# Top-64 cross attention in a two-layer decoder: mask, tables and certificate in a PSUM bank, an accumulating mean, and one PSUM buffer for the scores

## The edit

One half of `wide[1]`, a PSUM buffer of 1024 columns, no longer takes scores. It holds the mask of the candidates, copies of the two tables `ranks` and `places`, a rounding constant and the certificate `b_right`. All scores go through `wide[0]`: TensorE makes the scores of a pair's second tile after ScalarE has copied the first, and ScalarE's two copies of a slot lie between its other work. The first threshold is now the mean of the second to fourth largest of the 16 blocks, by one accumulating pass per tile, and fills one entry of the list instead of five. Half the count and its rounding become one operation with a table that is shifted to match.

```diff
@@ -60,9 +60,11 @@
 SUNK = 2.0 ** 100
 RANK = K_TOP - 7
 ROUNDS = 4
-OVER = 5
+OVER = 1
 LIST = OVER + 8 * ROUNDS
 OUTSIDE = float(SC - K_TOP - 1 - K_TOP)
+FLOOR_AT = float((SC - K_TOP - 1 - K_TOP) // 2)
+HALVED = 0.5 - 0.25 / (OUTSIDE + 7.0)
 
 
 def decoder(nc, t):
@@ -189,21 +191,24 @@
         b_pT = yT
         b_o = y[:].rearrange("p t d -> p (t d)")
         b_cand = b.take(2, NBLK * 8)
-        b_mask = b.take(2, NBLK * 8)
         b_list = b.take(2, LIST)
         b_hit = b.take(2, LIST)
-        b_sum3 = b.take(2)
+        b_part48 = b.take(2, NBLK * 3)
         b_c0 = b.take(2)
         b_neg = b.take(4, 2)
         b_edge = b.take(2, 2, 9)
         b_near = b.take(2, 9)
         b_cnt = b.take(2, 2)
-        b_half = b.take(2)
         b_pos = b.take(2)
         b_cut = b.take(2, 2)
         b_sum = b.take(2, 2)
-        b_right = b.take(2)
         b_bad = b.take(2)
+
+        b_mask = half(1, 0)[:, 0:2 * NBLK * 8].rearrange("p (k n) -> p k n", k=2)
+        b_ranks = half(1, 0)[:, 384:384 + LIST]
+        b_places = half(1, 0)[:, 448:457]
+        b_round = half(1, 0)[:, 460:462]
+        b_right = half(1, 0)[:, 464:466]
         b_all = b.take(4, 2)
         b_den = b.take(2)
         b_r = b.take(2)
@@ -557,9 +562,9 @@
                 u, qt = j // 2 % 2, 2 * (j % 2)
                 if qt == 0 and k == 0:
                     pe.wait_ge(sem(f"b_head{u}_loaded"), i * HEAD_DMAS + HEAD_DMAS * (1 + j // 4))
-                wait(pe, "b_s_copied", i * 8 + (2 * j + k - 1))
+                wait(pe, "b_s_copied", i * 8 + (2 * j + k))
                 for hh in range(2):
-                    last = nc.tensor.matmul(wide[k][:, 512 * hh:512 * hh + 512],
+                    last = nc.tensor.matmul(wide[0][:, 512 * hh:512 * hh + 512],
                                             b_q[:, u, (qt + k) * P:(qt + k + 1) * P],
                                             b_k[:, u, 512 * hh:512 * hh + 512], start=True, stop=True)
                 last.then_inc(sem("b_scores"), 1)
@@ -588,15 +593,16 @@
                                             start=(kt == 0), stop=(kt == CTB - 1))
                 last.then_inc(sem("b_o_ps"), 1)
 
-            def b_slot(i, j, more=True):
+            def b_slot(i, j, left=PAIRS):
 
                 two, three = back(i, j, 2), back(i, j, 3)
-                if more:
-                    for k in range(2):
-                        b_scores(i, j + 1, k)
+                if left > 1:
+                    b_scores(i, j + 1, 1)
                 if three:
                     b_turn(*three, 1)
                     b_attend(*three, 0)
+                if left > 2:
+                    b_scores(i, j + 2, 0)
                 if two and not (isinstance(i, int) and i * 4 + j - 2 >= PAIRS):
                     b_turn(*two, 0)
                 if three:
@@ -604,15 +610,16 @@
 
             for k in range(2):
                 b_scores(0, 0, k)
+            b_scores(0, 1, 0)
             for j in range(4):
                 b_slot(0, j)
             with pe.Fori(1, PAIRS // 4 - 1) as i:
                 for j in range(4):
                     b_slot(i, j)
             for j in range(4):
-                b_slot(PAIRS // 4 - 1, j, more=j < 3)
+                b_slot(PAIRS // 4 - 1, j, left=4 - j)
             for j in range(3):
-                b_slot(PAIRS // 4, j, more=False)
+                b_slot(PAIRS // 4, j, left=0)
             pe.wait_ge(sem("b_bad"), 1)
             pe.wait_ge(sem("b_out"), PAIRS)
             nc.tensor.matmul(bank[0][:, 0:2], ones[:], b_bad, start=True, stop=True).then_inc(sem("b_bad_ps"), 1)
@@ -968,7 +975,7 @@
 
                 act.wait_ge(sem("b_scores"), i * 8 + (2 * j + k + 1))
                 wait(act, "b_weights", i * 8 + (2 * j + k - 7))
-                nc.scalar.activation(b_x[:, (2 * j + k) % 8, :], wide[k][:], ACT.Copy).then_inc(sem("b_s_copied"), 1)
+                nc.scalar.activation(b_x[:, (2 * j + k) % 8, :], wide[0][:], ACT.Copy).then_inc(sem("b_s_copied"), 1)
 
             def b_signs(i, j, k):
 
@@ -1002,10 +1009,9 @@
                 two, three = back(i, j, 2), back(i, j, 3)
                 if isinstance(i, int) and i * 4 + j - 2 >= PAIRS:
                     two = None
-                if more:
-                    for k in range(2):
+                for k in range(2):
+                    if more:
                         b_copy(i, j + 1, k)
-                for k in range(2):
                     if three:
                         b_weights(*three, k)
                     if two:
@@ -1381,15 +1387,15 @@
             def b_rounds(i, j, there):
 
                 ranked = b_cand.rearrange("p k (n r) -> p k n r", r=8)
-                after(max(there))
+                guess, above, cut, found = [0, 0], [0, 0], [0, 0], [0, 0]
+                for k in range(2):
+                    after(there[k])
+                    guess[k] = stepped(nc.vector.tensor_scalar(b_part48[:, k, :].rearrange("p (n r) -> p n r", r=3),
+                                                               ranked[:, k, :, 1:4], 1.0 / (3 * NBLK), 0.0,
+                                                               ALU.mult, ALU.add, accum_out=b_list[:, k, 0:1]))
                 nc.vector.tensor_reduce(b_neg[:, j, :], ranked[:, :, :, 0], AX.X, ALU.max, negate=True)
-                total = stepped(nc.vector.tensor_reduce(b_sum3, ranked[:, :, :, 2], AX.X, ALU.add))
-                after(total)
-                guess = stepped(nc.vector.tensor_scalar(b_list[:, :, 0:OVER], b_sum3.unsqueeze(2).broadcast_to([P, 2, OVER]),
-                                                        1.0 / NBLK, None, ALU.mult))
-                above, cut, found = [0, 0], [0, 0], [0, 0]
                 for k in range(2):
-                    after(guess)
+                    after(guess[k])
                     above[k] = stepped(nc.vector.tensor_scalar(b_mask[:, k, :], b_cand[:, k, :], b_list[:, k, 0:1], 0.0,
                                                                ALU.is_ge, ALU.add, accum_out=b_c0[:, k:k + 1]))
                 for k in range(2):
@@ -1407,7 +1413,7 @@
                             cut[k] = stepped(nc.vector.match_replace(b_cand[:, k, :], eight[:, k, :], b_cand[:, k, :], MARK))
                 for k in range(2):
                     after(found[k])
-                    ins = nc.vector.scalar_tensor_tensor(out=b_hit[:, k, :], in0=ranks[:], scalar=b_c0[:, k:k + 1],
+                    ins = nc.vector.scalar_tensor_tensor(out=b_hit[:, k, :], in0=b_ranks, scalar=b_c0[:, k:k + 1],
                                                          in1=b_list[:, k, :], op0=ALU.is_equal, op1=ALU.mult,
                                                          accum_out=b_edge[:, j % 2, k, 0:1])
                 ins.then_inc(sem("b_te"), 1)
@@ -1415,16 +1421,14 @@
             def b_cut_off(i, j):
 
                 dve.wait_ge(sem("b_z"), i * 8 + (2 * j + 2))
-                halved = stepped(nc.vector.tensor_scalar(b_half, b_cnt[:, j % 2, :], 0.5 - OUTSIDE, 0.5, ALU.add, ALU.mult))
+                whole = stepped(nc.vector.scalar_tensor_tensor(out=b_pos, in0=b_cnt[:, j % 2, :], scalar=HALVED, in1=b_round,
+                                                               op0=ALU.mult, op1=ALU.add))
                 next8 = [0, 0]
                 for k in range(2):
                     next8[k] = stepped(nc.vector.max(b_edge[:, j % 2, k, 1:9], b_z[:, (2 * j + k) % 4, :]))
-                    if k == 0:
-                        after(halved)
-                        whole = stepped(nc.vector.tensor_scalar(b_pos, b_half, ROUND, None, ALU.add))
                 for k in range(2):
                     after(max(next8[k], whole))
-                    ins = nc.vector.scalar_tensor_tensor(out=b_near[:, k, :], in0=places[:], scalar=b_pos[:, k:k + 1],
+                    ins = nc.vector.scalar_tensor_tensor(out=b_near[:, k, :], in0=b_places, scalar=b_pos[:, k:k + 1],
                                                          in1=b_edge[:, j % 2, k, :], op0=ALU.is_equal, op1=ALU.mult,
                                                          accum_out=b_cut[:, j % 2, k:k + 1])
                 ins.then_inc(sem("b_cut"), 1)
@@ -1473,6 +1477,9 @@
                 if one:
                     b_cut_off(*one)
 
+            nc.vector.tensor_copy(b_ranks, ranks[:])
+            nc.vector.tensor_copy(b_places, places[:])
+            nc.vector.memset(b_round, ROUND)
             link(nc.vector.memset(b_right, 1.0))
             for j in range(4):
                 b_slot(0, j)
@@ -1851,7 +1858,7 @@
         "ctxV": keep(np.concatenate([ctx.reshape(B, CTB, P, H, DH), np.ones((B, CTB, P, H, 1), np.float32)], -1)
                      .transpose(2, 0, 3, 1, 4).reshape(P, B * H * CTB * V1)),
         "ranks": np.broadcast_to(np.arange(RANK + OVER - 1, RANK - 8 * ROUNDS - 1, -1, dtype=np.float32), (P, LIST)).copy(),
-        "places": np.broadcast_to(ROUND + np.arange(9, dtype=np.float32), (P, 9)).astype(np.float32),
```

(1 more changed line is left out.)

## The program it belongs to

```python
def _straight_through_topk_fwd_math(scores):
    soft = jax.nn.softmax(scores, axis=-1)
    vals, idx = jax.lax.top_k(soft, K_TOP)            # K_TOP = 64
    ...
    hard = jnp.zeros_like(soft).at[b_i, h_i, q_i, idx].set(vals)
    return hard / (hard.sum(axis=-1, keepdims=True) + 1e-09)
q = _split_heads(jnp.einsum('bsd,ed->bse', query, Wq))
k = _split_heads(jnp.einsum('bsd,ed->bse', key, Wk))
v = _split_heads(value)
scores = jnp.einsum('bhqa,bhka->bhqk', q, k) * SCALE
w = _straight_through_topk_fwd_math(scores)
e = jnp.einsum('bhqv,bhva->bhqa', w, v)
```

## Baseline

| what | value |
|---|---|
| median of 3 runs | 1608.67 us (1608.49 to 1609.0) |
| profiled execution | 1609.43 us, span 1607.6 us |
| TensorE (PE) busy | 1239.7 us (77%) |
| VectorE (DVE) busy | 1306.7 us (81%) |
| ScalarE (ACT) busy | 945.4 us (59%) |
| GpSimd (POOL) busy | 703.5 us (44%) |

### Its profile

One profiled execution on the slowest core, in us unless ns is written; L12 is line 12 of the kernel. 1 busy time (PEld: TensorE's weight loads), 2 busy tenths in 40 slices (PEclk: granted clock), 3 DMA queues, 4 the chain that ended last, 5 costly groups with the idle time before them and its releaser, 6 DMA issues.

```text
span 1607.6 us, 24580 instructions
## 1 busy us (share of the span) xinstructions
PE 1239.7 (77%) x5424; PEld 949.8 (59%) x5424; DVE 1306.7 (81%) x6061; ACT 945.4 (59%) x1732; POOL 703.5 (44%) x405
## 2 busy tenths in 40 slices
PE   5796288778878777777878778777835789999987
PEld 2552177767767666666766767666813455555564
DVE  5445999999999999999999999999468744554545
ACT  4334676766866767667666666766411377774331
POOL 0400676767767667666666766767301000000000
PEclk9888555555555555555555555555558789999978
DMA  8014000000000000000000000000000211110001
GB/s 301 0 62 147 24 15 16 10 10 19 10 10 20 10 10 19 10 10 14 15 10 11 18 10 10 16 4 1 1 2 1 91 42 44 45 43 5 1 1 53
DMA packets 34606, 45.83 MB, mean 29 GB/s; under 512 B 5330, under 2 KB 27396, under 8 KB 33796
## 3 DMA queue, kind: packets, MB, share of 16 engines
q1 hardware_dynamic: 34564, 45.34, 8.7%
HBM read 36.41 MB, written 8.91 MB: 28 GB/s over the span
## 4 chain that ended last, share of the span: by engine, by line
DVE 62%; PE 23%; issue 7%; ACT 3%; DMA 2%; SPq 1%; POOL 1%; DVEq 0%; POOLq 0%; ACTq 0%
DVE work L1376 16%; DVE work L1421 9%; DVE work L1397 8%; DVE work L1407 6%; DVE work L1403 6%; PE wide L480 5%; PE bank L745 5%; DVE work L1388 4%; PE wide L473 3%; DVE work L1393 2%; PE wide L735 2%; PE bank L754 2%; PE bank L463 1%; DVE work L1410 1%; PE wide L726 1%
## 5 line engine op out<-in xcount | busy, mean ns | idle before, releaser
L586 PEld LDWEIGHTS bank<-vB,yT 128*128 128x128 f32 x2048 | 452.6, 333 | 0.0
L586 PE MATMUL bank<-vB,yT 128*128 (+1 forms) x2048 | 439.7, 366 | 0.0
L977 ACT ACTIVATE work<-work 128x1024 bf16<-128x1024 f32 x128 | 145.9, 1140 | 304.9 <-DVE work L1410 304.9
L1184 POOL TENSOR_SCALAR work<-work 128x1024 bf16<-128x1024 bf16 x128 | 133.9, 1046 | 346.9 <-ACT work L977 341.5
L1188 POOL TENSOR_TENSOR work<-work 128x1024 f32<-128x1024 f32 x128 | 272.6, 2130 | 20.6 <-POOL work L1184 10.1
L1376 DVE MAX8 work<-work 128x8 f32<-128x64 f32 x2048 | 265.1, 208 | 0.0
L1421 DVE MAX8 work<-work 128x8 f32<-128x1024 f32 x128 | 154.2, 1214 | 0.0
L986 ACT ACTIVATE work<-work 128x1024 bf16<-128x1024 f32 x128 | 149.5, 1168 | 4.2 <-DVE work L1427 4.2
L988 ACT ACTIVATE work<-work 128x1024 f32<-128x1024 f32 x128 | 148.8, 1163 | 0.0
L998 ACT ACTIVATE yT<-wide 128x512 f32<-128x512 f32 x256 | 139.9, 606 | 6.9 <-PE wide L574 6.9
L562 PE MATMUL wide<-work 128*128 128x512 bf16 x256 | 119.0, 617 | 21.7 <-DMA work<-bk_dram 12.6
(11 more groups left out here) (262 smaller groups left out, 2245.8 us busy)
## 6 DMA issues: line engine op xcount, KB each, us to landing
work<-bk_dram SPq DMA_DIRECT2D x64, 96.0 KB
bk_dram<-work SPq DMA_DIRECT2D x8, 384.0 KB, 4.9
work<-bq_dram SPq DMA_DIRECT2D x64, 48.0 KB
work<-dq_dram SPq DMA_DIRECT2D x64, 48.0 KB
work<-dk_dram SPq DMA_DIRECT2D x64, 48.0 KB
vB<-in_ctxV SPq DMA_DIRECT2D x1, 2176.0 KB, 8.9
ctxT<-in_ctxT SPq DMA_DIRECT2D x1, 2048.0 KB, 16.9
work<-bk_dram SPq DMA_DIRECT2D x32, 64.0 KB
```

What stands on the lines that cost most here:

```text
L586: last = nc.tensor.matmul(bank[j % 2][:, k * V1:(k + 1) * V1], b_pT[:, k, kt * P:(kt + 1) * P], vB[:, bass.ds((i * 2 + j // 2) * (CTB * V1 ...
L977: nc.scalar.activation(b_sgn[:, k, :], b_x[:, 2 * j + k, :], ACT.Sign, scale=-1.0, bias=b_edge[:, j % 2, k, 0:1], accum_out=b_cnt[:, j % 2 ...
```

## A guess before measuring

VectorE was taken to bound the cross-attention stage, about 15 us a pair. Saving 2.9 us on each of 64 pairs, 186 us all on the path, leaves 1423 us; predicted 1422 us, range 1390 to 1470.

## On the chip

Run time went up by 180.3%.

The changed kernel took 4506.68 us (median of 4 runs, 4505.2 to 4507.6) against 1608.58 us (1605.69 to 1609.0) for the kernel before: a ratio of 2.8026 with a 95% interval of 2.7978 to 2.8075. Run again later, unchanged, the same program took 1447.32 us, a ratio of 0.8999 (0.8970 to 0.9028). Both times are the change's, and they differ by one branch.

What follows compares the result with a forecast made beforehand.

Steps and rivals of the forecast that it cites:

- its likeliest case: Selection stage: the certificate holds for every row, so the general path adds nothing; faster at chance 0.95.
- the right rival: Selection: a row's narrower list fails the certificate, the general path redoes everything, time near 3700 us; chance of slower 0.03.
- Its price, 3700 us: General path: some 15 scans of 1024 scores on each of 128 tiles at 1.215 us bring the time near 3700 us.
- GpSimd holds VectorE up: Masking, places and mean: VectorE passes with two SBUF tensors, or the plain scaling, wait for GpSimd's; PSUM operands or accumulating free them.
- 2.9 us off each pair: VectorE, per pair: 1.5 us in masking, 0.7 in places, 0.6 in the mean, about 0.1 for an operation left out.
- a quicker nine-element pass: VectorE's passes over the places: nine elements should go quicker than 128, giving some 10 us more.
- TensorE's growing share: Score-tile pairs: VectorE then needs about 12.1 us a pair, as much as TensorE at the present clock; set against some 10 us.
- 344 ns for the masking and the places: VectorE's freed masking and places passes: each takes at most the comparison's 344 ns, down from about 1.09 and 0.70 us.

## Review

### Why the prediction was wrong

**The measured outcome.** Of the 4507 us of the first timing, 3058 are the general path, which repeats the whole selection by scans of 1024 scores when the certificate leaves any row open. VectorE is busy for 2734 us with its six costliest groups there: 1100.0 and 157.2 us of scans, 1082.7 and 154.8 of replacements, 156.7 for the weights, 82.5 for loading the values to replace. The stage ahead of it was 159.6 us faster than before, as the change meant it to be. When the same program was run again it did not enter the path and took 1447.32 us. So the main cause is a branch that was taken, not a slower operation.

**What was shown of the branch, and what was not.** The branch goes by the count of open row slots, 256 in all, one for each partition and each tile of a pair. Two or three open ones are enough: with the old mean and the short list the program took 4512.75 us, and marks at its end (copies that stand in the trace where the count of open slots reaches 1, 2, 4 and so on) stood for 1 and 2 and not for 4. None of the change's parts opens a row alone: the new mean and list on the kernel before took 1568.0 us, the new halving 1535.29, the PSUM placement with one score buffer 1453.35, all without the path. The whole change opened none in 11 later executions on three chips. The shorter list had room there: the counts of candidates above the new threshold, kept on the chip, went from 28 to 56, and the list serves 25 to 57, so by a single count above. What left a row open in the first timing is therefore not settled. The kernel before, in the runs that first timing is compared with, stayed at 1608.58 us. The first timing's program had no such marks, so neither the row nor the number of open rows can be read from it; neither its inputs nor its chip are on record. Different numbers in a row (a count two above the largest seen would do) or something of that chip are possible and were not seen.

**The step of the prediction that failed** is its likeliest case: that the certificate holds for every row, which left 0.03 for the other way and put the general path at nothing in the sum; in the first timing it was taken and cost 3058 us. It named the right rival, the general path, with a row whose narrower list fails as its ground; the later runs neither repeat that nor exclude it for the first timing. Its price, 3700 us, was too low by 800: it counted 15 scans at 1.215 us on each of 128 tiles, 2333 us. The path has 16 passes of that length per tile (2495 us in all), the weights and value loads (239 us), and 324 us in which VectorE does other work or waits.

**That GpSimd holds VectorE up was right.** Passes with two SBUF operands waited for a running GpSimd product. With one operand in PSUM the masking of a tile went from 1093 to 285 ns and the places from 702 to 211, and a masking pair ran beside a GpSimd product in 0.48 us. It is the overlap that costs, and not the place of the operand by itself: with the new halving alone the pass over the places kept two SBUF operands, started ahead of the product, and took 212 ns. The Trainium skill states this in SBUF — State Buffer, section Who interferes with whom: a VectorE instruction with two SBUF inputs contends with a GpSimd instruction that reads SBUF, and the scaling form that writes out its accumulator is not among those that take the shared ports. The trace agrees with both, the second by the accumulating mean's 190 ns against 928 for the plain form.

**The size of the gain was off in two terms that did not cancel.** The prediction took 2.9 us off each pair, 186 us in all, and let a quicker nine-element pass and TensorE's growing share cancel. From 300 to 900 us the kernel before had 1232 block scans, 38.5 pairs, and 596.45 us of VectorE work, 15.5 us a pair; the change had 1493, 46.7 pairs, and 546.64 us, 11.7 a pair. VectorE's work fell by 3.8 us, not 2.9; a part of that is that the sum put 344 ns for the masking and the places, which took 285 and 211. But a pair took 600 / 46.7 = 12.9 us: 1.1 us of it came back as waiting, nearly all (53.0 us in that stretch) at the operation with which VectorE takes up TensorE's weighted values and the next pair's copied scores. Of this the trace puts 15.7 us down to TensorE. The other 37.3 us are 12 waits of some 3 us, one at each turn of VectorE's loop of four pairs, while packets of instructions arrive by DMA. That VectorE waits for its own instructions there is read from this coincidence, and from its absence in the kernels with the old mean; no run changes the loop's length alone. TensorE was busy for 515 of 600 us and itself waited 55.5 us for ScalarE to empty the one score buffer. The net is 2.7 us a pair, and 161 us in the whole program (1608 to 1447), and 1447 us lies inside the predicted 1390 to 1470. That is luck in part, as more work saved than forecast met a wait that no term of the sum held.

**Which part brings it.** With the PSUM placement and the one score buffer alone, and the mean and the halving as before, the program took 1453.35 us including some 7 us for marks, as the whole change with marks did (1454.17): these two, which no run separates, are enough for all of the gain. The parts do not add up: on the kernel before, the new mean alone saved 40 us and the new halving alone 73, each in one run. On top of the placement they brought nothing, though not for slack: with the old mean and halving VectorE was busy for 585 of 600 us, at 12.5 us a pair. The new ones took its work to 11.7 us, and the waits at the loop's turn, 37.3 us for 46.7 pairs or 0.8 us a pair, took the same time back.

### What to carry to other kernels

A program with a fallback that data can enter has two times, and the price of the fallback (here 3058 us, opened by two or three of 256 slots) has to stand in the forecast with its own chance; when a time jumps by more than any changed operation can cost, look first which branch ran. Marks behind a count at the end of a program, or a run with the branch closed, tell a selection that fails from a slow one in one run. A small operation that takes far longer than its elements is a wait in disguise: find what runs beside it in the timeline, and once it is freed, look for what the freed engine waits for then, as here at its loop's turn.

### What the runs showed of the hardware that was not expected

One operation less shifted the others against GpSimd's work: with the halving alone, all operands still in SBUF, the passes over nine places fell from 702 to 212 ns and the masking from 1092 to 954, and the program from 1608 to 1535 us, though the edit removes only some 0.15 us a pair.

At each turn of its loop of four pairs VectorE waited some 3 us in the changed kernel (12 waits and 37.3 us from 300 to 900 us), while packets of instructions came in by DMA. The program has 94 such packets, five a turn in this stretch. The kernel before has 24, none in this stretch, and shows no such wait.

Reading the accumulator took longer after a pass that writes to PSUM than after one that writes to SBUF: 142 ns for the marking of the candidates in the changed kernel against 83 in the kernel before.

TensorE's mean granted clock was 0.50 from 300 to 900 us before, the lower of its two levels (1.2 of 2.4 GHz) throughout, with 471 of 600 us busy; after the change it was 0.57 with 515 busy, and the 16 instructions of one multiplication by the values took 2.26 us in some pairs and 3.43 in others.
